# Turned attention, a compact projection, C by DMA and a scan in place over four PSUM banks, in a hybrid Mamba and attention kernel

## The chip, the cores and the metric

The kernel runs on one core of a Trainium2 chip. The metric is the device time of one launch in microseconds; three runs of the kernel before gave 15,378.24 to 15,405.87 us, median 15,403.98. A further execution was profiled, and the rows below come from it.

## The reference, cut to what matters

The input holds 32 samples of 128 channels by 64 x 22 positions, fp32. Layer 0 normalises it, runs a Mamba block over the 64 sequences of length 22 in both directions, and adds the result. Layer 1 is additive attention over the 1,408 tokens of a sample and a mixture of 8 experts with two chosen.

```python
xz = x @ in_w.T
xi, z = jnp.split(xz, 2, axis=-1)          # 256 channels each
xc = silu(conv_b + causal convolution of xi over 4 taps)
dt, Bm, Cm = jnp.split(xc @ xproj_w.T, [DT_RANK, DT_RANK + D_STATE], axis=-1)   # 8, 16, 16
dt = softplus(dt @ dt_w.T + dt_b)
h = exp(dt * A) * h + (dt * xc) * Bm       # for each of 256 x 16 states, along the sequence
y = sum over states of h * Cm
y = (y + xc * Dp) * silu(z)
...
t = tanh(f[:, :, None, :] + g[:, None, :, :] + b1)     # f = x W1[:h], g = x W1[h:]
e = exp(einsum('bija,a->bij', t, w2) + b2) * strictly_lower_triangle
out = (e / (sum_j e + 1e-10)) @ x
```

## The kernel before

**Loops.** A loop body handles one sample (32 samples, three of the bodies at the ends are partial) and overlaps it with the rest of the sample before. The 64 sequences are cut in three chunks of 22, 21 and 21 sequences (484, 462 and 462 columns), each in two directions: six units. A unit has 16 scan steps K; a step takes 16 channels x 8 states in the 128 partitions, twice (j = 0, 1) for the 16 states. So a sample has 96 steps and 192 scans.

**One step.** ScalarE writes the decay factors exp(dt * A) for both j into PSUM banks 0 and 1 (line 711), leaving out the first position of each sequence, where a zero stands for good. GpSimd multiplies the broadcast dt*u by B into DBU (line 671). VectorE scans from those two into HS in SBUF (line 1050) and multiplies HS by C, which lies in PSUM banks 2 and 3, into HC (line 1061). TensorE sums HC over states (line 857) into bank 4, and VectorE gates it (line 1073). The broadcasts of dt and dt*u (tile RR) come through DRAM: two stores a unit (line 628) and four loads of 231 KB for each pair of steps (line 640), all on SP's queue.

**One unit ahead.** While a unit is scanned, the next is prepared: convolution and its tanh (lines 869, 729, 1082); the delta projection with a folded 256 x 256 matrix w_dt (line 884), its bias and a clamp on VectorE (lines 1107, 1110), exp on ScalarE (line 735), logarithm with a table load (line 741), maximum on VectorE (line 1115), dt*u on GpSimd (line 680); B by matmuls with replicated weights w_bc and a copy (lines 893, 748). C is computed the same way (line 838) into its two banks at a unit's start, after the last product of the unit before.

**Attention and experts.** For a tile of 128 queries and a range of keys ("pass") ScalarE makes 16 tanh (line 760), TensorE sums them into scores (line 908), ScalarE takes exp (line 768), GpSimd masks the diagonal tile (line 686), TensorE transposes (line 918), VectorE copies to ET (line 1122), and TensorE multiplies by the normalised tokens XH (line 929). VectorE normalises tokens (lines 1146, 1152, 1165, 1192) and scales the result (line 1132); for the experts it ranks the router's logits (lines 1216 to 1220).

**Order.** Every engine runs a fixed list of jobs in order. A planner in the kernel (`plan`, `arrange`) gives each job an engine, a cost in us, a due time in steps and what it follows, plays the list through once, and of the ready jobs of an engine takes the one due first. Waits are semaphores. Three PSUM banks, 5 to 7, are handed out to the jobs that need one for a while; a body ends with a barrier of all engines.

## Time and profile before

| | us |
|---|---|
| median of three runs | 15,403.98 |
| profiled execution | 15,424.69 |
| its span, first to last instruction | 15,423.0 |
| VectorE idle in the span | 1,545.2 |
| moved by DMA | 1,751.31 MB, mean 114 GB/s |

Busy time is time in which an engine executes; the idle time in front of a group of instructions is put down to the one that released it. TensorE records a matmul of fp32 as two, so its counts are twice the number of calls.

### The profile page before, as it was taken

How to read it: one execution, taken by the hardware profiler on the slowest of the kernel's cores; microseconds unless marked ns; L12 is line 12 of the kernel's file. 1: busy time of each engine (PE TensorE's matmuls, PEld its weight loads, DVE VectorE, ACT ScalarE, POOL GpSimd, SP SyncE). 2: the span in 40 equal slices, each digit the busy share in tenths (PEclk: the TensorE clock that was granted, in tenths of full speed). 3: DMA queues.
4: the chain of work that ended last, by engine and by line, in shares of the span. 5: the costliest groups of instructions: out<-in, count | busy, mean ns of one | idle time of the engine just before them, and what ended most of it. 6: DMA issues, size and time to landing. Idle time of an engine off the chain costs nothing. (4 is left out here: it accounts for less than half of the span.)

```text
span 15423.0 us, 205065 instructions
## 1 busy us (share of the span) xinstructions
PE 13418.6 (87%) x65468; PEld 5769.8 (37%) x65468; DVE 13877.8 (90%) x19364; ACT 11227.7 (73%) x20814; POOL 7674.7 (50%) x4170
## 2 busy tenths in 40 slices
PE   6888888888888888888888888888888888888888
PEld 2333333333333333333333333333333333333333
DVE  7998999998999999999999989999998999889995
ACT  4777777767777677777777777777777777677776
POOL 4544455444554455555555545555544555445552
PEclk8999999999999999999999999999999999999998
DMA  4433344434343434444443434434433334333441
GB/s 119 120 114 112 114 115 121 113 113 116 112 119 114 113 115 116 115 118 114 114 115 114 120 109 116 116 115 119 116 114 112 113 115 118 112 113 114 114 119 54
DMA packets 989144, 1751.31 MB, mean 114 GB/s; under 512 B 70426, under 2 KB 967107, under 8 KB 987972
## 3 DMA queue, kind: packets, MB, share of 16 engines
q1 hardware_dynamic: 987972, 1736.82, 39.5%
q8 instruction: 596, 9.76, 0.3%
q14 instruction: 576, 4.72, 0.1%
HBM read 1527.98 MB, written 208.61 MB: 113 GB/s over the span
## 5 line engine op out<-in xcount | busy, mean ns | idle before, releaser
L671 POOL TENSOR_TENSOR DBU<-RR,BR 128x924 f32<-128x924 f32 (+1 forms) x3072 | 6712.2, 2186 | 6199.2 <-DVE HS L1050 5866.4
L1050 DVE TENSOR_TENSOR_SCAN HS<-ps,DBU 128x484 f32<-128x484 f32 (+1 forms) x6144 | 6711.1, 1120 | 568.7 <-ACT ps L711 530.2
L760 ACT ACTIVATE THS<-GR,FC 128x384 f32<-128x384 f32 (+11 forms) x10752 | 5760.2, 597 | 314.5 <-PE ps L908 282.2
L711 ACT ACTIVATE ps<-RR,aneg 128x462 f32<-128x462 f32 (+1 forms) x6144 | 3840.9, 631 | 2442.1 <-DVE HS L1050 2031.1
L1061 DVE TENSOR_TENSOR HC<-HS,ps 128x924 f32<-128x924 f32 (+1 forms) x3072 | 3467.3, 1130 | 287.5 <-PE ps L838 126.3
L857 PE MATMUL ps<-HC,sel 128*32 128x484 f32 (+1 forms) x12288 | 2933.3, 599 | 196.8 <-DVE HC L1061 196.3
L908 PE MATMUL ps<-THS,w2b 128*32 128x512 f32 (+8 forms) x21504 | 2652.3, 510 | 326.5 <-ACT THS L760 313.7
L857 PEld LDWEIGHTS ps<-HC,sel 128*32 128x32 f32 x12288 | 713.6, 114 | 1936.6 <-issue 1428.7
L869 PE MATMUL ps<-XP,w_conv 128*128 128x462 f32 (+1 forms) x3088 | 1406.5, 599 | 26.1 <-DVE G L1095 20.4
L908 PEld LDWEIGHTS ps<-THS,w2b 128*32 128x32 f32 x21504 | 548.4, 111 | 1604.8 <-ACT THS L760 869.9
L838 PE MATMUL ps<-XC,w_bc 128*128 128x462 f32 (+1 forms) x1536 | 861.7, 718 | 272.8 <-issue 193.0
L869 PEld LDWEIGHTS ps<-XP,w_conv 128*128 128x128 f32 x3088 | 577.3, 197 | 767.0 <-issue 684.9
L991 PE MATMUL ps<-ew,X3T 128*128 128x512 f32 x1408 | 796.7, 649 | 68.9 <-DVE PR L1238 28.9
L884 PE MATMUL ps<-XC,w_dt 128*128 128x462 f32 (+1 forms) x1544 | 706.2, 580 | 61.1 <-DVE XC L1082 34.0
L729 ACT ACTIVATE TH<-ps 128x462 f32<-128x462 f32 (+1 forms) x772 | 426.1, 552 | 422.9 <-PE ps L870 159.5
L893 PE MATMUL ps<-XC,w_bc 128*128 128x462 f32 (+1 forms) x1544 | 701.5, 581 | 31.5 <-ACT GR L787 25.1
L1004 PE MATMUL ps<-ident,PR 128*128 128x128 f32 x5632 | 703.6, 280 | 0.0
L680 POOL TENSOR_TENSOR SP<-DT,XC 128x462 f32<-128x462 f32 (+1 forms) x386 | 502.9, 1319 | 386.6 <-DVE DT L1115 386.6
L1004 PEld LDWEIGHTS ps<-ident,PR 128*128 128x128 f32 x5632 | 676.6, 197 | 0.0
L929 PEld LDWEIGHTS ps<-XH,ET 128*128 128x128 f32 x4224 | 524.6, 197 | 314.6 <-issue 119.0
L929 PE MATMUL ps<-XH,ET 128*128 128x129 f32 x4224 | 573.9, 287 | 73.3 <-DVE ET L1122 39.2
L838 PEld LDWEIGHTS ps<-XC,w_bc 128*128 128x128 f32 x1536 | 360.6, 247 | 711.0 <-issue 711.0
(138 smaller groups left out, 12551.9 us busy)
## 6 DMA issues: line engine op xcount, KB each, us to landing
RR<-hand SPq DMA_DIRECT2D x4096, 231.0 KB
RR<-hand SPq DMA_DIRECT2D x2056, 242.0 KB
hand<-DT SPq DMA_DIRECT2D x128, 462.0 KB, 6.1
hand<-SP SPq DMA_DIRECT2D x128, 462.0 KB, 6.3
hand<-DT SPq DMA_DIRECT2D x65, 484.0 KB, 2.9
hand<-SP SPq DMA_DIRECT2D x65, 484.0 KB, 2.9
XL<-in_x SPq DMA_DIRECT2D x33, 704.0 KB, 4.7
XB<-in_x SPq DMA_DIRECT2D x64, 256.0 KB, 5.7
```

Source lines behind the costliest of these rows:

```text
L671: pool.tensor_tensor(DBU[:, K % 2, :, 0:w], RR[:, K // 2 % 2, 1, g % 2, 0:w].unsqueeze(1).broadcast_to([P, NSH, w]), BR[:, u % 2, :, 0:w], ...
L711: act.activation(ps[:, DA_BANK + j, 0:w].rearrange("p (s v) -> p s v", v=V)[:, :, 1:V], RR[:, K // 2 % 2, 0, g % 2, 0:w].rearrange("p (s v ...
L760: act.activation(THS[:, t % RING, 0:L], GR[:, a:a + L], ACT.Tanh, bias=FC[:, 16 * it + 4 * q + r:16 * it + 4 * q + r + 1]).then_inc(th_att, 1)
L838: last = pe.matmul(ps[:, C_BANK + j, 0:w], w_bc[:, d, k, NSH + j, :], XC[:, u % 2, k, 0:w], start=(k == 0), stop=(k == H2 - 1))
L857: last = pe.matmul(ps[32 * t:32 * t + 32, Y_BANK, 0:w], sel[:, par, :], HC[:, (2 * b + i) % NHC, j, 0:w], start=False, stop=(2 * r + i) % ...
L869: pe.matmul(o, w_conv[:, d, t, h * P:(h + 1) * P], taken(d, c, t), start=(t == 0), stop=False)
L908: pe.matmul(ps[32 * q:32 * q + 32, S, 0:L], w2b[:, r, :], THS[:, (t + q) % RING, 0:L], start=(r == 0), stop=(r == 3), skip_group_check=Tru ...
L929: last = pe.matmul(ps[:, A, 0:P + 1], ET[:, jt * P:(jt + 1) * P], XH[:, jt, :], start=(jt == 0), stop=(jt == it))
L991: pe.matmul(ps[:, A, 0:4 * P], X3T[:, k * P:(k + 1) * P], ew[:, 4 * e:4 * e + 4, :].rearrange("p e n -> p (e n)"), start=True, stop=True). ...
L1004: pe.matmul(o, PR[:, e, :], ident[:, :], start=False, stop=False)
L1050: dve.tensor_tensor_scan(HS[:, K % 2, j, 0:w], ps[:, DA_BANK + j, 0:w], DBU[:, K % 2, j, 0:w], 0.0, ALU.mult, ALU.add).then_inc(scan_done, 1)
L1061: dve.tensor_tensor(HC[:, K % NHC, :, 0:w], HS[:, K % 2, :, 0:w], ps[:, C_BANK:C_BANK + NSH, 0:w], ALU.mult).then_inc(hc_done, 1)
```

## The change

- **Scan in place.** Decay factors go to four PSUM banks, two for even and two for odd steps; the exponential covers whole rows. The scan writes its result over them. The product reads it there, with C from a new SBUF tile CR. HS goes.
- **Sequence starts.** After dt*u is made, GpSimd writes 1e25 at the first position of each sequence of dt, so that the decay factor there becomes 0. Both stores of dt and dt*u follow the second dt*u.
- **Compact projection.** One matmul pair gives the 40 rows dt, B, C; ScalarE copies them to CP, with a row of ones under them. The delta projection is one matmul of 41 rows, bias included. B and C are stored to DRAM (job bs) and loaded back broadcast to 128 partitions (jobs bl and cl, two loads each), one unit ahead, in two buffers.
- **Softplus.** ScalarE writes |d| and relu(d) from PSUM, then exp(-|d|) and ln(1 + .); GpSimd adds. Bias, clamp and maximum on VectorE go.
- **Turned attention.** A pass takes a tile of 128 keys and a block of up to 512 queries, so scores come out with keys in the partitions. Exponentials stay in a long tile EX that the sum reads directly; transposes, their copy and ET go. Number of passes (21 a sample) and columns are as before.
- **Moved from VectorE to GpSimd.** The normalisations xh and x3n, the layer-norm weight (ow), and three of the ranking's operations; the ranking is one comparison, the three on GpSimd and a reduction. yn adds from PSUM directly.
- **Start.** w_dt and CP are first set by memset, and two loads into w_dt wait for that.

```diff
-        w_bc = sb("w_bc", [P, DIRS, H2, 2 * NSH, P])
-        w_dt = sb("w_dt", [P, DIRS, H2, 2 * P])
+        w_cp = sb("w_cp", [P, DIRS, H2, RANK + 2 * STATE])
+        w_dt = sb("w_dt", [CPR, DIRS, 2 * P])
+        CP = sb("CP", [CPR, CW])
-        HS = sb("HS", [P, 2, NSH, CW])
+        CR = sb("CR", [P, 2, NSH, CW])
-        EX = sb("EX", [P, 2, PW])
-        ET = sb("ET", [P, TOK])
+        EX = sb("EX", [P, (BLOCKS[2][0] + 1) * PW + P * 6])
-        DA_BANK, C_BANK, Y_BANK = 0, 2, 4
+        DA_BANK, Y_BANK = 0, 4
+        NEVER = 1e25
...
+        late_loads = [(w_dt[0:RANK, :, :], dt_wT.rearrange("d r n -> r d n")), (w_dt[CPN:CPR, :, :], dt_b.unsqueeze(0))]
...
+            passes = [(1, kt) for kt in range(CUT, 7)] + [(2, kt) for kt in range(NT)] if prev else []
+            if cur:
+                passes += [(0, kt) for kt in range(3)] + [(1, kt) for kt in range(CUT)]
...
-                            add(("exp", K, j), "act", 0.58, K - 0.6 + 0.3 * j, K >= 1 and ("scan", K - 1, j) or None,
+                            add(("exp", K, j), "act", 0.58, K - 1.0 + 0.3 * j, K >= 2 and ("con", K - 2) or None,
-                        add(("c", u), "pe", 3.8, NG * u - 0.5, u and ("con", NG * u - 1) or None, u and ("x3", u, 1) or None)
-                        add(("sp", u, h), "dve", 0.57, at + 9 + 0.2 * h, ("l", u))
+                        add(("sp", u, h), "pool", 1.3, at + 9.6 + 0.2 * h, ("l", u), h and ("sp", u, 0) or None)
+                    add(("cp1", u), "pe", 1.9, at + 6, ("x3", u, 1), frees=("cp2", u))
+                    add(("bs", u), "sp", 1.5, at + 7.5, ("cp2", u), not first and u >= 2 and ("con", NG * (u - 2)) or None)
+                    add(("bl", u), "sp", 3.0, at + 11.5, ("bs", u), not first and u >= 2 and ("dbu", NG * (u - 1) - 1) or None)
+                    add(("cl", u), "sp", 3.0, at + 13, ("bl", u), not first and u >= 2 and ("con", NG * (u - 1) - 1) or None)
+                    add(("l", u), "act", 3.0, at + 9, ("e", u, 1))
...
+                        if what in ("bl", "cl"):
+                            sp.wait_ge(st_bc, 16 * (u - U0 + 1))
+                            if not first and u >= 2:
+                                sp.wait_ge(dbu_done if what == "bl" else hc_done, NG * (u - 1))
+                            for j in range(NSH):
+                                row = SS * j + (STATE if what == "cl" else 0)
+                                sp.dma_start((BR if what == "bl" else CR)[:, u % 2, j, 0:w],
+                                             hand_bc[u % 2, row:row + SS, 0:w].unsqueeze(1).broadcast_to([SS, DL, w])
...
+                        if what == "sp":
+                            pool.tensor_tensor(DT[:, h, 0:w], DT[:, h, 0:w], SP[:, h, 0:w], ALU.add).then_inc(dt_done, 1)
...
+                            if h == H2 - 1:
+                                pool.wait_ge(du_ready, i + 1)
+                                pool.memset(DT[:, :, 0:w].rearrange("p h (s v) -> p h s v", v=V)[:, :, :, 0:1], NEVER).then_inc(dt_marked, 1)
...
-                            if K >= 1:
-                                act.wait_ge(scan_done, NSH * (K - 1) + j + 1)
-                            act.activation(ps[:, DA_BANK + j, 0:w].rearrange("p (s v) -> p s v", v=V)[:, :, 1:V],
-                                           RR[:, K // 2 % 2, 0, g % 2, 0:w].rearrange("p (s v) -> p s v", v=V)[:, :, 1:V],
-                                           ACT.Exp, scale=aneg[:, d, HALF * hb + 2 * t + par, j:j + 1]).then_inc(da_ready, 1)
+                            if K >= 2:
+                                act.wait_ge(hc_done, K - 1)
+                            act.activation(ps[:, DA_BANK + K % 2 * NSH + j, 0:w], RR[:, K // 2 % 2, 0, g % 2, 0:w], ACT.Exp,
+                                           scale=aneg[:, d, HALF * hb + 2 * t + par, j:j + 1]).then_inc(da_ready, 1)
+                            act.activation(CP[0:CPN, 0:w], ps[0:CPN, bank_of[("cp1", u)], 0:w], ACT.Copy).then_inc(cp_ready, 1)
+                            act.activation(SP[:, h, 0:w], o, ACT.Abs)
+                            act.activation(DT[:, h, 0:w], o, ACT.Relu).then_inc(dt_in, 1)
+                            act.activation(SP[:, h, 0:w], SP[:, h, 0:w], ACT.Exp, scale=-1.0).then_inc(e_done, 1)
...
-                            for jt in range(it + 1):
-                                last = pe.matmul(ps[:, A, 0:P + 1], ET[:, jt * P:(jt + 1) * P], XH[:, jt, :],
-                                                 start=(jt == 0), stop=(jt == it))
+                            for kt in range(it + 1):
+                                at = place_of(b, kt) + P * (it - max(kt, BLOCKS[b][0]))
+                                last = pe.matmul(ps[:, A, 0:P + 1], EX[:, at:at + P], XH[:, kt, :], start=(kt == 0),
+                                                 stop=(kt == it))
...
-                                if K >= 2:
-                                    dve.wait_ge(hc_done, K - 1)
                             dve.wait_ge(da_ready, NSH * K + j + 1)
-                            dve.tensor_tensor_scan(HS[:, K % 2, j, 0:w], ps[:, DA_BANK + j, 0:w], DBU[:, K % 2, j, 0:w], 0.0,
-                                                   ALU.mult, ALU.add).then_inc(scan_done, 1)
+                            a = ps[:, DA_BANK + K % 2 * NSH + j, 0:w]
+                            dve.tensor_tensor_scan(a, a, DBU[:, K % 2, j, 0:w], 0.0, ALU.mult, ALU.add).then_inc(scan_done, 1)
-                            dve.tensor_tensor(HC[:, K % NHC, :, 0:w], HS[:, K % 2, :, 0:w], ps[:, C_BANK:C_BANK + NSH, 0:w],
+                            dve.tensor_tensor(HC[:, K % NHC, :, 0:w], ps[:, DA_BANK + K % 2 * NSH:DA_BANK + K % 2 * NSH + NSH, 0:w], CR[:, u % 2, :, 0:w],
                                               ALU.mult).then_inc(hc_done, 1)
-                            dve.tensor_scalar(DT[:, h, 0:w], ps[:, bank_of[("dt1", u, h)], 0:w], dtb[:, d, h:h + 1], None,
-                            dve.tensor_scalar(SP[:, h, 0:w], DT[:, h, 0:w], 80.0, None, ALU.min).then_inc(tm_ready, 1)
-                            dve.tensor_tensor(DT[:, h, 0:w], DT[:, h, 0:w], SP[:, h, 0:w], ALU.max).then_inc(dt_done, 1)
-                            dve.tensor_copy(ET[:, a:b], ps[:, bank_of[("turn", p)], 0:b - a]).then_inc(et_ev, 1)
```

## Rows read from the trace of the kernel before

**Rows 1.** The page, part 1: busy time, share and instructions of each engine.

```profile
PE 13418.6 (87%) x65468; PEld 5769.8 (37%) x65468; DVE 13877.8 (90%) x19364; ACT 11227.7 (73%) x20814; POOL 7674.7 (50%) x4170
```

**Rows 2.** Window view of one loop body: length, busy PE, PEld, DVE, ACT, POOL.

```profile
5000.00:5461.00 461.00, 404.14 (x1988) 175.94 (x1982) 421.57 (x583) 337.15 (x626) 231.53 (x125) 0.95 0.40 113
```

**Rows 3.** VectorE by line: names, shapes, count, busy us, mean ns, idle before, releasers.

```profile
L1050 DVE TENSOR_TENSOR_SCAN HS<-ps,DBU 128x484 f32<-128x484 f32 (+1 forms) x6144 | 6711.1, 1120 | 568.7 <-ACT ps L711 530.2 <-POOL DBU L671 37.3
L1061 DVE TENSOR_TENSOR HC<-HS,ps 128x924 f32<-128x924 f32 (+1 forms) x3072 | 3467.3, 1130 | 287.5 <-PE ps L838 126.3 <-issue 89.7 <-DVE HS L1050 1.7
...
L1107 DVE TENSOR_SCALAR DT<-ps,dtb 128x462 f32<-128x462 f32 (+1 forms) x386 | 266.1, 689 | 2.5 <-PE ps L884 2.5
...
L1110 DVE TENSOR_SCALAR SP<-DT 128x462 f32<-128x462 f32 (+1 forms) x386 | 357.9, 927 | 13.2
...
L1115 DVE TENSOR_TENSOR DT<-DT,SP 128x462 f32<-128x462 f32 (+1 forms) x386 | 254.7, 700 | 3.8 <-ACT SP L741 2.6
...
L1122 DVE COPY ET<-ps 128x384 f32<-128x384 f32 (+3 forms) x672 | 379.2, 564 | 124.7 <-PE ps L918 121.9
...
L1132 DVE SCALAR_TENSOR_TENSOR T<-ps,rc,T 128x128 f32<-128x128 f32 x352 | 123.6, 351 | 12.3
...
L1146 DVE SCALAR_TENSOR_TENSOR YN<-OB,rs,lnw 128x128 f32<-128x128 f32 x352 | 223.7, 692 | 1.1 <-POOL rs L692 1.1
...
L1152 DVE TENSOR_TENSOR T<-YN,ps 128x512 f32<-128x512 f32 (+1 forms) x96 | 61.6, 642 | 11.7 <-PE ps L949 8.5
...
L1165 DVE TENSOR_SCALAR XH<-T,mv,rs 128x128 f32<-128x128 f32 x352 | 156.7, 505 | 0.7 <-POOL rs L692 0.7
...
L1192 DVE TENSOR_SCALAR X<-T,mv,rs 128x128 f32<-128x128 f32 x352 | 132.4, 434 | 14.7 <-DMA out<-X 12.3 <-POOL rs L692 2.2
...
L1217 DVE TENSOR_TENSOR PR<-LG 128x256 f32<-128x256 f32 (+1 forms) x96 | 101.2, 1054 | 0.0
...
L1219 DVE TENSOR_TENSOR PR<-PR 128x256 f32<-128x256 f32 (+1 forms) x96 | 38.7, 403 | 3.3
```

**Rows 4.** VectorE by line and form, the two forms of the scan.

```profile
L1050 DVE TENSOR_TENSOR_SCAN HS<-ps,DBU 128x462 f32<-128x462 f32 x4096 | 4412.8, 1105 | 375.0 <-ACT ps L711 370.4 <-POOL DBU L671 3.5
...
L1050 DVE TENSOR_TENSOR_SCAN HS<-ps,DBU 128x484 f32<-128x484 f32 x2048 | 2298.4, 1151 | 193.7 <-ACT ps L711 159.8 <-POOL DBU L671 33.8
```

**Rows 5.** ScalarE by line, over the whole span.

```profile
L729 ACT ACTIVATE TH<-ps 128x462 f32<-128x462 f32 (+1 forms) x772 | 426.1, 552 | 422.9 <-PE ps L870 159.5 <-DVE G L1095 146.4 <-PE ps L876 116.2
...
L741 ACT ACT_TABLE_LOAD x193 | 247.6, 1283 | 3.4
L735 ACT ACTIVATE SP<-SP 128x462 f32<-128x462 f32 (+1 forms) x386 | 228.6, 592 | 433.0 <-DVE SP L1110 433.0
...
L748 ACT ACTIVATE BR<-ps 128x462 f32<-128x462 f32 (+1 forms) x386 | 207.8, 547 | 6.7 <-PE ps L893 5.3
```

**Rows 6.** ScalarE by line and form, the two forms of the exponential.

```profile
L711 ACT ACTIVATE ps<-RR,aneg 128x441 f32<-128x441 f32 x4096 | 2532.1, 624 | 1263.6 <-DVE HS L1050 1251.2 <-DMA RR<-hand 1.2
...
L711 ACT ACTIVATE ps<-RR,aneg 128x462 f32<-128x462 f32 x2048 | 1308.8, 643 | 1178.4 <-DVE HS L1050 779.9 <-issue 360.4 <-PEq L1271 27.7
```

**Rows 7.** TensorE by line, over the whole span.

```profile
L838 PE MATMUL ps<-XC,w_bc 128*128 128x462 f32 (+1 forms) x1536 | 861.7, 718 | 272.8 <-issue 193.0 <-DVE HC L1061 58.3 <-PEq L1271 21.5
...
L884 PE MATMUL ps<-XC,w_dt 128*128 128x462 f32 (+1 forms) x1544 | 706.2, 580 | 61.1 <-DVE XC L1082 34.0 <-DVE DT L1107 26.5 <-ACT X L811 0.6
...
L893 PE MATMUL ps<-XC,w_bc 128*128 128x462 f32 (+1 forms) x1544 | 701.5, 581 | 31.5 <-ACT GR L787 25.1 <-DVE ET L1122 6.5
...
L918 PE MATMUL ps<-ident,EX 128*128 128x128 f32 x2112 | 377.2, 291 | 88.6 <-POOL EX L686 51.2 <-DVE DT L1107 24.0 <-issue 5.9
```

**Rows 8.** GpSimd by line, over the whole span.

```profile
L671 POOL TENSOR_TENSOR DBU<-RR,BR 128x924 f32<-128x924 f32 (+1 forms) x3072 | 6712.2, 2186 | 6199.2 <-DVE HS L1050 5866.4 <-issue 255.4 <-DMA RR<-hand 40.5
L680 POOL TENSOR_TENSOR SP<-DT,XC 128x462 f32<-128x462 f32 (+1 forms) x386 | 502.9, 1319 | 386.6 <-DVE DT L1115 386.6
```

**Rows 9.** One line's instructions, shortest, median and longest in ns.

```profile
L1110 DVE TENSOR_SCALAR SP<-DT x386: 401/414/2007, 68.3 to 15196.2; 128x462 f32<-128x462 f32 x128, 128x484 f32<-128x484 f32 x65
```

432 lines of the change are left out of this document (225 added, 207 removed).

## The prediction

> **What bounds the kernel now.** I read the busy line of the page first [rows 1]. VectorE is busy 13,877.8 us of a span of 15,423.0, so it stands idle for 1,545.2 us. TensorE is close behind (13,418.6), ScalarE has 4,195 us of idle time (15,423.0 less 11,227.8), GpSimd half the span. The window view of one loop body in the steady part [rows 2] says that this is so everywhere and not an average over unlike stages: of 461 us VectorE works 421.6, TensorE 404.1, ScalarE 337.2, GpSimd 231.5. A body is one sample and holds 96 scan steps, so a step takes 4.80 us, of which 4.39 are VectorE work.
>
> Then the groups of VectorE by line [rows 3]. A step is two scans (1.120 each) and one product with C (1.130), 3.37 us; the other 1.0 us of VectorE work is spread over small operations. Their idle columns show what ends last: the scan waits 530.2 us for ScalarE's exponentials, the product 126.3 us for the C matmuls of line 838, the copy of line 1122 121.9 us for the transposes. ScalarE's own idle time in front of its exponentials is mostly a wait for the scan (1,251.2 and 779.9 us) [rows 6], which is the shape of one engine holding up the others. So work taken off VectorE should show in the time nearly one for one, until ScalarE or TensorE is met.
>
> **VectorE, what goes** [rows 3]. Lines 1107, 1110 and 1115 (bias, clamp and maximum of the softplus) leave: 266.1 + 357.9 + 254.7 = 878.7 us. Line 1122, the copy of the turned scores, leaves: 379.2. Lines 1165 and 1192 (two normalisations) go to GpSimd: 156.7 + 132.4 = 289.1. Of the ranking, lines 1217 and 1219 and a twin of 1219 at line 1218 leave: 101.2 + 38.7 + 38.6 = 178.5; one comparison and the reduction stay. Lines 1146 and 1152 (223.7 + 61.6) become 352 operations of 128 columns with one PSUM input, as line 1132 is: 123.6; saved 161.7. Sum 1,887.2, and VectorE is left with 11,990.6. Part of what goes is waiting for GpSimd: line 1110 has a median of 414 ns and a mean of 927, with a longest of 2,007 [rows 3, 9], about the length of GpSimd's product of line 671 [rows 8]. That some of it returns on another two-input operation can be; below 100 us, not added.
>
> **The scan's new output.** It now writes the PSUM bank that it reads. No row has VectorE writing PSUM at length. The nearest are a VectorE operation with its source in PSUM (line 1107, 689 ns) and one all in SBUF (line 1115, 700 ns) at the same 462 or 484 columns [rows 3]: the place makes no difference there. I take 0, with bounds of -0.03 and +0.07 us a scan, about six times the difference of those two rows upwards: -180 to +430 us over 6144 scans. The product reads one PSUM and one SBUF operand before and after, only with the roles changed: 0. The Trainium skill (VectorE: DVE Perf Modes, Specifications and the section on the TRN2 errata) says that VectorE sits closer to SBUF and charges a PSUM source 62 cycles of 0.96 GHz more than an SBUF source; carried over to the output that is, as an estimate, 65 ns a scan or 397 us. The rows do not show that difference for sources; no row shows it for an output.
>
> **ScalarE.** The exponential now covers whole rows, 462 for 441 columns. The two forms, 624 ns and 643 ns, differ by 19 ns for 21 columns [rows 6], so each of the 6144 grows by about 19 ns: +117. Line 748, the copy of B, goes: -207.8; one copy of the compact projection per unit comes, 193 of 0.54: +104. The softplus now needs |d| and relu(d) from PSUM, 772 operations like line 729 at 552 ns [rows 5]: +426. The attention's hyperbolic tangents keep their number and their columns (336 a sample, 126,720 columns, by counting the passes in both versions). Sum 11,227.8 + 117 - 208 + 104 + 426 = 11,667. The wait of line 735 for the clamp, 433.0 us [rows 5], goes with the clamp. Table loads: 193 stand before the logarithm [rows 5]. Copy runs between them without one of its own; whether Abs and Relu do, no row shows. I take 0; two more loads of 1.283 us a unit would be 495 us of ScalarE. The Trainium skill (ScalarE: Activation LUTs, Table sets) says that relu, abs and copy are in every set, which makes it 0.
>
> **TensorE.** A matmul is two records: lines 893 and 884 have 772 matmuls each, 0.91 us apiece [rows 7]. C (861.7), B (701.5), the old delta projection (706.2) and the transposes (377.2) go, 2,646.6; 386 matmuls of the compact projection and 386 of the delta come at 0.91, 702. TensorE falls to 11,474. The C matmuls also stood at a unit's start with VectorE waiting behind them: 126.3 us of VectorE's idle go [rows 3].
>
> **GpSimd and the queue of SP.** GpSimd gets the softplus sum, 386 at the 1,319 ns of line 680 [rows 8], 509 us; 704 normalisations of 128 columns, 288 small ones for the ranking, 96 products with the layer-norm weight and 193 short memsets. No row has these forms; lines 671 and 680 fall by 0.87 us from about 938 to 470 columns, so 128 columns come to 0.3 to 0.7, and I take 0.5, 0.8, 1.3 and 0.2: 352 + 230 + 125 + 39. Sum 8,930, two thirds of the new span, so it does not bound by volume. But its queue is in order, and behind the two sums, the two products of line 680 and the memset (5.5 us) wait the 2.19 us product of line 671 and then the scan. From the end of scan K-3 to scan K pass three products and four scans, 7.9 us; the burst and two of line 671 need 5.5 + 4.4 = 9.9. A stall of 0 to 2 us a unit; I take 0.8 for 192 units: 150 us, bounds 0 and 400. SP gets five more issues a unit beside some 32, one store and four loads. B is loaded behind the store, C behind B, and both stand ahead of later loads of the broadcasts; GpSimd lost only 40.5 us to those loads in all [GpSimd's row of line 671, rows 8], so I take 0, up to 200.
>
> **VectorE's idle time after.** 126 (C) and 125 (the copy) go from the 1,545. The 530 behind the exponentials is the uncertain term. With four banks the exponential of step K may start after the product of K-2, one scan earlier, so it is covered by two scans and a product (3.37 us) and not by one scan and a product (2.25). The logarithm holds ScalarE for two table loads and two activations, 2 x 1.283 + 2 x 0.59 = 3.75 us [rows 5]; with an exponential of 0.64 behind it that overran the old cover by 2.1 us a unit (about 400 of the 530) and overruns the new one by 1.0 (about 200). Against this ScalarE's spare time falls from 1.25 us a step to 0.5. I take 650, bounds 250 and 1,150. The rest of the idle time, 764 us (the end of each body, the ends of the program, the experts' matmuls), I leave as it is.
>
> **Sum.** 11,991 + 764 + 650 + 150 = 13,555 us, and about 45 for the longer chain at the program's start, where two loads now wait for a memset: 13,600. The profiled execution took 15,424.69 us, its span 15,423.0; the median of the runs is 15,403.98, 0.13% lower, and I leave that out. It is 11.8% less.
>
> **Rivals.**
> 1. ScalarE joins as a bound. For it: 11,667 of busy time is 86% of 13,600, and it has new work in the same place as the logarithm (four operations, 2.2 us). Against: its idle time that is not a wait for VectorE is 4,195 less 2,031 and 433, 1,731 us, so by itself it ends near 13,400. If each unit loses 3.5 us there and not 1.0, that is 500 more on the scan: 14,100, and up to 14,350 with the slow scan output. Chance 0.22.
> 2. The stalls vanish. The wait for exponentials falls to 250, GpSimd's to 0: 11,991 + 764 + 250 = 13,005 to about 13,350. Chance 0.16.
> 3. The road from the softplus to the next unit becomes the bound: logarithm, four GpSimd operations, both stores behind the last of them, load. It has about six steps of room, some 25 us, and needs 3.75 + 5.5 + two or three products of line 671 + store and load. If it is late by 5 us a unit: +960, 14,560. Against: the loads cost almost nothing now. Chance 0.07.
> 4. Slower. Reading and writing one bank in one instruction costs the scan a further cycle per column. The two forms of the scan differ by 46 ns for 22 columns [rows 4], 2.09 ns a column; a third beat of 1.05 ns over 469 columns is 0.49 us, 3,010 us over all scans: 16,600. It decides from (15,424 - 13,600) / 6144 = 0.30 us a scan on. Against: at two beats a column there is one for the read and one for the write. Chance 0.05.
> 5. The order that the planner writes out wastes what is freed, no change within 0.2% (what a measurement of this kernel can tell from none). Chance 0.01.
>
> **Numbers.** The forecast, 13,350 to 13,900, has 0.49. The range 13,050 to 14,350 takes in rivals 1 and 2 and the bounds of the scan's output and leaves out 0.13. Faster 0.94, same 0.01, slower 0.05.
>
> **What would show it.** The scan's mean within 1.09 to 1.19 us at 462 or 484 columns; VectorE's busy time 11,900 to 12,200; ScalarE's 11,550 to 11,800 with 193 loads before the logarithm; TensorE's near 11,500 and GpSimd's near 8,900. In the idle columns: no wait for C matmuls, the scan's wait for exponentials 250 to 1,150, its wait for line 671's product 40 to 400. Wrong would be a scan above 1.3 us, more table loads, or a scan waiting over 1,200 us for ScalarE.

## The result, and the profile after

The changed kernel takes 14,580.27 us (median of 4 runs, 14,570.76 to 14,594.12) against 15,404.92 of the kernel before (median of 4): a ratio of 0.9453, 95% interval 0.9438 to 0.9468. It is 5.5% faster where 11.8% were forecast, and it lies 230 us above the upper end of the range. The rows below are of an execution of 14,594.12 us with a span of 14,592.3.

The page of the changed kernel, part 1:

```profile
PE 12037.0 (82%) x60268; PEld 4924.2 (34%) x60268; DVE 12280.7 (84%) x16437; ACT 11453.1 (78%) x21393; POOL 8912.5 (61%) x5847
```

Against [rows 1], VectorE works 1,597 us less, but the span fell by 831 only. Its idle time went from 1,545 to 14,592.3 - 12,280.7 = 2,311.6 us. So half of what was freed turned up again as idle time. GpSimd is where the forecast had it (8,930), and ScalarE is 214 us below it (11,667).

The window view of one loop body of the changed kernel (now 436 us long), columns as in [rows 2]:

```profile
5000.00:5436.00 436.00, 364.51 (x1834) 148.22 (x1833) 374.41 (x497) 348.66 (x649) 268.18 (x177) 0.93 0.46 135
```

In [rows 2] VectorE had 39 us of idle time in a body, ScalarE 124, TensorE 57. Now they have 62, 87 and 71. None of the three is full, and no other is near.

VectorE by line in the changed kernel, columns as in [rows 3]:

```profile
L1151 DVE TENSOR_TENSOR_SCAN ps<-ps,DBU 128x484 f32<-128x484 f32 (+1 forms) x6144 | 6749.1, 1129 | 1322.5 <-ACT ps L824 1078.0 <-POOL DBU L774 236.0
L1161 DVE TENSOR_TENSOR HC<-ps,CR 128x924 f32<-128x924 f32 (+1 forms) x3072 | 3478.6, 1133 | 86.7 <-PE ps L968 8.4
...
L1173 DVE TENSOR_TENSOR G<-ps,G 128x462 f32<-128x462 f32 (+1 forms) x384 | 243.9, 635 | 95.2 <-PE ps L968 95.2
...
L1224 DVE SCALAR_TENSOR_TENSOR T<-YN,rs,ps 128x128 f32<-128x128 f32 x352 | 99.5, 343 | 128.5 <-PE ps L1050 128.5
...
L1243 DVE TENSOR_SCALAR FC<-FC,b1c 128x64 f32<-128x64 f32 (+1 forms) x96 | 86.4, 900 | 3.4
...
L1134 DVE BATCH_NORM_STATS2 st<-OB 128x6 f32<-128x128 f32 x352 | 77.2, 280 | 91.0 <-ACT OB L898 91.0
L1277 DVE SCALAR_TENSOR_TENSOR LP<-RK,LP 128x32 f32<-128x32 f32 (+1 forms) x96 | 73.3, 763 | 3.3
...
L1281 DVE TENSOR_TENSOR LP<-LP,MX 128x32 f32<-128x32 f32 (+1 forms) x96 | 56.2, 586 | 3.3
L1206 DVE TENSOR_SCALAR rc<-ps 128x1 f32<-128x1 f32 x352 | 53.5, 152 | 173.1 <-PE ps L1030 170.5
```

The scan in place costs 1,129 ns where it cost 1,120 [rows 3]: the new output is free within 9 ns. The wait for C is gone. The scan's wait for the exponential is 1,078.0 us where it was 530.2, its wait for GpSimd 236.0 where it was 37.3. Behind them stand waits that were small before: line 1206 for the attention's sum (170.5, where its twin in the kernel before waited 53.0), line 1224 for the matmuls of line 1050 (128.5, was 8.5), the statistics of line 1134 for ScalarE (91.0, was 7.6).

ScalarE and GpSimd by line in the changed kernel, same columns:

```profile
L882 ACT ACTIVATE THS<-GR,FC 128x512 f32<-128x512 f32 (+6 forms) x10752 | 5800.5, 597 | 244.3 <-PE ps L1016 130.6 <-issue 72.5 <-DVE FC L1243 24.5
L824 ACT ACTIVATE ps<-RR,aneg 128x484 f32<-128x484 f32 (+1 forms) x6144 | 3850.4, 643 | 1600.5 <-DVE HC L1161 1059.8 <-issue 344.3 <-DMA RR<-hand 177.1
...
L871 ACT ACT_TABLE_LOAD x193 | 247.6, 1283 | 3.5
...
L860 ACT ACTIVATE DT<-ps 128x462 f32<-128x462 f32 (+1 forms) x386 | 214.3, 555 | 0.0
L859 ACT ACTIVATE SP<-ps 128x462 f32<-128x462 f32 (+1 forms) x386 | 212.6, 551 | 115.4 <-PE ps L1003 115.0
```

```profile
L774 POOL TENSOR_TENSOR DBU<-RR,BR 128x924 f32<-128x924 f32 (+1 forms) x3072 | 6698.7, 2184 | 3902.2 <-DVE ps L1151 3117.5 <-DMA RR<-hand 499.8 <-issue 253.6
L781 POOL TENSOR_TENSOR DT<-DT,SP 128x462 f32<-128x462 f32 (+1 forms) x386 | 449.2, 1181 | 450.4 <-ACT SP L871 450.4
L788 POOL TENSOR_TENSOR SP<-DT,XC 128x462 f32<-128x462 f32 (+1 forms) x386 | 448.5, 1183 | 0.0
...
L742 POOL TENSOR_SCALAR XH<-T,mv,rs 128x128 f32<-128x128 f32 x352 | 275.8, 794 | 10.1 <-PE ps L1030 6.4
```

The exponential of step K waits 1,059.8 us for the product of step K-2, while the scan of step K waits 1,078.0 us for the exponential: each waits for the other, in turn. GpSimd's product waits 499.8 us for its loads of dt*u where it waited 40.5 [rows 8].

How that happens shows in the timeline of the longest of these waits in the sampled body, in the changed kernel. Line 882 is the attention's tanh, lines 859 to 871 are the softplus, line 890 is the attention's exponential, line 664 stores dt and dt*u, line 694 loads them (columns: start, length, engine, line, operation, count, idle before):

```profile
5105.11 1.25 ACT L824 ACTIVATE ps<-RR,aneg 128x484 f32<-128x484 f32 x2 [1.28 <-DVE HC L1161]
...
5106.31 1.32 ACT L882 ACTIVATE THS<-GR,FC 128x512 f32<-128x512 f32 x2
...
5107.53 0.54 ACT L859 ACTIVATE SP<-ps 128x462 f32<-128x462 f32 x1
...
5107.97 0.54 ACT L860 ACTIVATE DT<-ps 128x462 f32<-128x462 f32 x1
...
5108.40 0.72 ACT L882 ACTIVATE THS<-GR,FC 128x512 f32<-128x512 f32 x1
...
5109.01 0.58 ACT L865 ACTIVATE SP<-SP 128x462 f32<-128x462 f32 x1
...
5109.49 1.94 ACT L882 ACTIVATE THS<-GR,FC 128x512 f32<-128x512 f32 x3
...
5111.00 2.23 DVE L1161 TENSOR_TENSOR HC<-ps,CR 128x968 f32<-128x968 f32 x2
5111.33 0.54 ACT L859 ACTIVATE SP<-ps 128x462 f32<-128x462 f32 x1
5111.77 0.54 ACT L860 ACTIVATE DT<-ps 128x462 f32<-128x462 f32 x1
5112.34 0.59 ACT L865 ACTIVATE SP<-SP 128x462 f32<-128x462 f32 x1
...
5112.95 1.28 ACT L871 ACT_TABLE_LOAD   x1
...
5114.24 1.07 ACT L871 ACTIVATE SP<-SP 128x462 f32<-128x462 f32 x2
...
5115.22 0.26 ACT L933 ACTIVATE X<-ps 128x128 f32<-128x128 f32 x1
...
5115.49 1.28 ACT L890 ACT_TABLE_LOAD   x1
...
5116.78 0.69 ACT L890 ACTIVATE EX<-ps,b2c 128x512 f32<-128x512 f32 x1
...
5117.37 3.16 ACT L882 ACTIVATE THS<-GR,FC 128x512 f32<-128x512 f32 x5
...
5119.73 0.37 SPq L664 DMA_DIRECT2D hand<-DT  x1
...
5120.43 0.65 ACT L824 ACTIVATE ps<-RR,aneg 128x484 f32<-128x484 f32 x1
...
5121.18 2.31 DVE L1151 TENSOR_TENSOR_SCAN ps<-ps,DBU 128x484 f32<-128x484 f32 x2 [7.96 <-ACT ps L824]
...
5125.98 8.65 SPq L694 DMA_DIRECT2D RR<-hand  x8
...
5135.73 4.29 POOL L774 TENSOR_TENSOR DBU<-RR,BR 128x924 f32<-128x924 f32 x2 [6.30 <-DMA RR<-hand]
```

VectorE ends its products at 5113.2, so the banks are free by then at the latest. ScalarE is in the middle of a run of softplus and attention work that goes without a pause from its last decay factors, ended at 5106.4, to the next at 5120.43: its list holds them only there. Eleven tanh instructions of the attention are 7.1 us of that run. The scan waits 7.96 us. ScalarE is not full over the body (349 of 436 us), yet it is the last one here. The dt of this unit is stored at 5119.73; the loads for the next unit go out from 5125.98, and GpSimd's product that needs them starts at 5135.73 after a wait of 6.30 us: that is rival 3's road, 20 us long from the end of the logarithm.

### The profile page after: what moved, and what is told of

Same layout as the page of the kernel before. It is cut to its first block and busy times, and to the rows that moved or that the text cites. A ratio compares the mean times of both kernels' runs of the same rounds, so it can differ in the third digit from the quotient of the medians.

```text
span 14592.3 us, 193647 instructions
## 1 busy us (share of the span) xinstructions
PE 12037.0 (82%) x60268; PEld 4924.2 (34%) x60268; DVE 12280.7 (84%) x16437; ACT 11453.1 (78%) x21393; POOL 8912.5 (61%) x5847
## 5 line engine op out<-in xcount | busy, mean ns | idle before, releaser
L774 POOL TENSOR_TENSOR DBU<-RR,BR 128x924 f32<-128x924 f32 (+1 forms) x3072 | 6698.7, 2184 | 3902.2 <-DVE ps L1151 3117.5
L1151 DVE TENSOR_TENSOR_SCAN ps<-ps,DBU 128x484 f32<-128x484 f32 (+1 forms) x6144 | 6749.1, 1129 | 1322.5 <-ACT ps L824 1078.0
L882 ACT ACTIVATE THS<-GR,FC 128x512 f32<-128x512 f32 (+6 forms) x10752 | 5800.5, 597 | 244.3 <-PE ps L1016 130.6
L824 ACT ACTIVATE ps<-RR,aneg 128x484 f32<-128x484 f32 (+1 forms) x6144 | 3850.4, 643 | 1600.5 <-DVE HC L1161 1059.8
L1161 DVE TENSOR_TENSOR HC<-ps,CR 128x924 f32<-128x924 f32 (+1 forms) x3072 | 3478.6, 1133 | 86.7 <-PE ps L968 8.4
L781 POOL TENSOR_TENSOR DT<-DT,SP 128x462 f32<-128x462 f32 (+1 forms) x386 | 449.2, 1181 | 450.4 <-ACT SP L871 450.4
L1030 PE MATMUL ps<-XH,EX 128*128 128x129 f32 x4224 | 614.6, 301 | 99.5 <-POOL EX L799 54.6
L1030 PEld LDWEIGHTS ps<-XH,EX 128*128 128x128 f32 x4224 | 554.0, 209 | 247.6 <-issue 137.4
L1041 PE MATMUL ps<-w_fo,G 128*128 128x128 f32 x2816 | 415.8, 317 | 243.2 <-issue 204.3
L987 PE MATMUL ps<-XP,w_z 128*128 128x462 f32 (+1 forms) x772 | 465.5, 692 | 141.6 <-ACT DT L860 84.8
L1290 DVE TENSOR_TENSOR PR<-ps,LP 128x512 f32<-128x512 f32 x704 | 475.3, 679 | 48.4 <-PE ps L1092 39.6
```

Source lines behind the costliest of these rows:

```text
L774: pool.tensor_tensor(DBU[:, K % 2, :, 0:w], RR[:, K // 2 % 2, 1, g % 2, 0:w].unsqueeze(1).broadcast_to([P, NSH, w]), BR[:, u % 2, :, 0:w], ...
L824: act.activation(ps[:, DA_BANK + K % 2 * NSH + j, 0:w], RR[:, K // 2 % 2, 0, g % 2, 0:w], ACT.Exp, scale=aneg[:, d, HALF * hb + 2 * t + pa ...
L882: act.activation(THS[:, t % RING, 0:width(p, q)], GR[:, start_of(p, q):edges(p)[1]], ACT.Tanh, bias=FC[:, 16 * kt + 4 * q + r:16 * kt + 4 ...
L1030: last = pe.matmul(ps[:, A, 0:P + 1], EX[:, at:at + P], XH[:, kt, :], start=(kt == 0), stop=(kt == it))
L1151: dve.tensor_tensor_scan(a, a, DBU[:, K % 2, j, 0:w], 0.0, ALU.mult, ALU.add).then_inc(scan_done, 1)
L1161: dve.tensor_tensor(HC[:, K % NHC, :, 0:w], ps[:, DA_BANK + K % 2 * NSH:DA_BANK + K % 2 * NSH + NSH, 0:w], CR[:, u % 2, :, 0:w], ALU.mult) ...
```

## The experiments

Each is the changed kernel with the edit shown. The middle column is the ratio to the kernel before with its interval, the last what it gained over the changed kernel, (0.9453 - ratio) x 15,405 us. The interval of such a gain is some 45 us to either side, worked out from those of the two ratios. The lists of e2, e10, e11, e12, e14 and e15 are those of the changed kernel; in all other runs the planner's input differs, so it draws up new ones.

| | median us | ratio | gain, us |
|---|---|---|---|
| e1_old_cover | 14,536.37 | 0.9418 (0.9393 to 0.9442) | 54 |
| e2_no_log_table | 14,292.07 | 0.9256 (0.9233 to 0.9279) | 303 |
| e3_loads_ahead | 14,543.47 | 0.9429 (0.9404 to 0.9453) | 37 |
| e4_exp_first | 14,651.39 | 0.9489 (0.9466 to 0.9513) | -55 |
| e5_measured_costs | 14,658.44 | 0.9492 (0.9472 to 0.9511) | -60 |
| e6_norms_back | 14,748.76 | 0.9551 (0.9531 to 0.9570) | -151 |
| e7_scan_to_sbuf | 15,491.95 | 1.0033 (1.0021 to 1.0044) | -894 |
| e8_costs_exp_chain | 14,799.19 | 0.9580 (0.9560 to 0.9600) | -196 |
| e9_due_only | 14,707.10 | 0.9521 (0.9500 to 0.9541) | -105 |
| e10_half_sums | 14,513.01 | 0.9400 (0.9378 to 0.9422) | 82 |
| e11_half_product | 14,296.87 | 0.9257 (0.9236 to 0.9277) | 302 |
| e12_half_dbu | 14,419.23 | 0.9336 (0.9314 to 0.9358) | 180 |
| e13_softplus_dve | 14,496.85 | 0.9391 (0.9375 to 0.9407) | 96 |
| e14_half_tanh | 14,221.65 | 0.9211 (0.9195 to 0.9226) | 373 |
| e15_no_log_half_product | 13,963.73 | 0.9047 (0.9032 to 0.9062) | 625 |
| e16_softplus_dve_lists | 14,599.09 | 0.9462 (0.9445 to 0.9480) | -14 |
| e17_half_product_replanned | 14,126.77 | 0.9148 (0.9131 to 0.9165) | 470 |
| e18_unit_earlier | 14,306.17 | 0.9263 (0.9246 to 0.9280) | 293 |

**Is the longer cover of the exponential worth anything?** e1 makes it wait for the scan before, as in the kernel before.

```diff
-  add(("exp", K, j), "act", 0.58, K - 1.0 + 0.3 * j, K >= 2 and ("con", K - 2) or None,
+  add(("exp", K, j), "act", 0.58, K - 0.6 + 0.3 * j, K >= 2 and ("con", K - 2) or None, K >= 1 and ("scan", K - 1, j) or None,
...
+  if K >= 1:
+      act.wait_ge(scan_done, NSH * (K - 1) + j + 1)
```

> Undoes one part: the exponential of step K waits again for scan K-1 of its own half, as before, on top of the product of K-2; its due time in the planner is the old one (K - 0.6). The four banks, the scan in place and all else stay. Theory L (ScalarE's written order makes the scan's wait: long rows of other work between two exponentials, mainly around the logarithm): the earlier release is worth about one scan, 1.1 us, in each of some 14 waits a body, so 32 x 14 x 1.1 = about 500 us are lost: 15,050 to 15,150, the wait of the scan for ScalarE near 1,500. Theory B (ScalarE is short of time altogether, 78% busy with waits it can't avoid): the release time matters little, under 150 us lost, 14,580 to 14,730. The prediction's step (cover grows from 2.25 to 3.37 us) wants at least 192 x 1.1 = 210 us.

The scan's wait for ScalarE rises only from 1,078.0 to 1,248.2 us, and the time is, if anything, lower. Together with the list drawn up for it, the earlier release that four banks allow is worth nothing here. e9 keeps the new release and moves only the due time to K - 0.6: 105 us slower than the change and 159 slower than e1, outside what either theory named. Since the lists of e1 and e9 differ too, the pair does not part the release from the luck of a list.

> Only the due time of the exponential is the old one, K - 0.6, the release (product of K-2) stays the new one. It parts the two edits of e1_old_cover, which was 44 us faster than the change. If the earlier release is worth 1.1 us a wait, this kernel is 150 to 500 us faster than e1_old_cover: 14,040 to 14,390. If the release is worth nothing because other waits take its place (theory C), it stays within 60 us of it: 14,480 to 14,600.

**Does the logarithm's stretch cost what the forecast said?** e2 leaves out the logarithm (an exponential stands in its place), and with it the table loads.

```diff
-  act.activation(SP[:, h, 0:w], SP[:, h, 0:w], ACT.Ln, bias=1.0).then_inc(sp_ready, 1)
+  act.activation(SP[:, h, 0:w], SP[:, h, 0:w], ACT.Exp, bias=1.0).then_inc(sp_ready, 1)
```

> The logarithm of the softplus is replaced by an exponential, which leaves the logarithm out of what is computed; both table loads of each unit go (2 x 193 x 1.283 = 495 us of ScalarE), the written order of all engines stays. Theory L: each run around the logarithm is 2.57 us shorter; of the six units of a body three or four show a wait behind it, so 32 x 3.5 x 2.57 = about 290 us come back: 14,290 (14,200 to 14,380), and the scan's wait for ScalarE falls from 1,078 to about 790. Theory B (ScalarE's time counts one for one wherever it is taken): the whole 495 come back, 14,085. Theory Q (the scan waits because loads sit behind the store of B and C in SP's queue): under 100 us.

ScalarE's busy time falls by 527 us, the scan's wait to 788.3, the time by 303. So table loads explain a part, and 788 us of waiting stay without them.

**Do the five new issues on SP hold up the loads?** e3 tells the planner that the store of B and C takes 6.0 us to land, so that their loads are put later in SP's list.

```diff
-  put(events, (now + lag[e], next(tick), 1, e, k))
+  put(events, (now + (6.0 if k[0] == "bs" else lag[e]), next(tick), 1, e, k))
```

> Only SP's written order changes: the planner counts 6.0 us instead of 2.0 for the store of B and C to land, so 4 loads of the broadcasts of dt and dt*u come ahead of the loads of B, which wait for that store. Theory Q (SP stands 758 us waiting for that store, 3.9 us each of 193 times, with loads behind it; the waits of GpSimd and ScalarE for loads grew to 500 and 177 us from it, and those make dbu and the exponentials late): the GpSimd wait for loads falls under 250, ScalarE's under 80, the scan's wait for GpSimd from 236 to about 100, and 150 to 400 us come back: 14,200 to 14,430. Theory L: loads are late where nobody needs them yet, the time stays within 60 us of 14,580.

What SP's queue waits for at that line, in the changed kernel and then in e3:

```profile
SPq L680 <- DMA hand_bc<-CP: 758.0, 193, 8.9
```

```profile
SPq L680 <- DMA hand_bc<-CP: 101.4, 67, 2.8
```

The wait falls by 657 us, and the time by 37, within the two intervals. SP's wait was real and cost nearly nothing. But GpSimd's wait for its loads of dt*u did not fall with it, 584.7 us after 499.8, so e3 does not say what those late loads cost.

**Can the list be mended?** e4 puts the exponentials four steps ahead in ScalarE's list, e5 gives the planner measured costs, e8 both in a milder form.

```diff
-  add(("exp", K, j), "act", 0.58, K - 1.0 + 0.3 * j, K >= 2 and ("con", K - 2) or None,
-      fresh and ("load", K // 2, 0) or None, j == 1 and ("exp", K, 0) or None)
+  add(("exp", K, j), "act", 0.58, K - 4.0 + 0.3 * j, K >= 2 and ("con", K - 2) or None,
+      fresh and ("load", K // 2, 0) or None, ("exp", K, 0) if j else K >= 1 and ("exp", K - 1, 1) or None)
```

> The planner's due time of the exponential is K - 4.0 instead of K - 1.0, and the exponentials follow each other in order, so ScalarE takes one as soon as it is free of what it waits for in the planner's play, ahead of attention and softplus work. The order of all engines changes with it. Theory L: the waits of the scan for ScalarE shrink from 1,078 to 600 to 800 us, the time to 14,200 to 14,400. Theory B: attention work is only pushed behind, the scan's wait moves to other places, 14,500 to 14,700.

> The planner's costs are set to what the trace of the changed kernel shows, and nothing else: logarithm job 3.8 us for 3.0, normalisations on GpSimd 0.8 a tile for 0.45, the power jobs 1.0, sums and products of the softplus on GpSimd 1.2, stores of dt 5.0 and of B and C 4.0 us to land for 2.0. Theory P (the waits come from lists written for other durations; the work is balanced enough to run tighter): 150 to 400 us come back, 14,180 to 14,430. Theory C (each list has its jobs in a fair order, the waits come from chains between engines that no order hides, now that VectorE has less to do in between): within 80 us of 14,580.

> The costs of e5_measured_costs, with the exponentials one step earlier due (K - 2.0) and in order among themselves. Theory P: the scan's wait for ScalarE falls under 700 us and the time to 14,100 to 14,350. Theory C: what the scan gains appears as waits of the other operations, as in e4_exp_first; 14,500 to 14,700.

All three are slower, e4 by 55 us, little more than the intervals allow, e8 by 196 us. The scan in e4, from VectorE by line:

```profile
L1151 DVE TENSOR_TENSOR_SCAN ps<-ps,DBU 128x484 f32<-128x484 f32 (+1 forms) x6144 | 6711.2, 1127 | 1047.3 <-POOL DBU L774 566.8 <-ACT ps L824 476.0
```

And what GpSimd waits for in e4:

```profile
POOL DBU L774 <- DMA RR<-hand: 1097.2, 356, 12.6
```

The wait for exponentials more than halves, as meant, and the wait for GpSimd takes its place: GpSimd waits 1,097.2 us for its loads instead of 499.8, which fits a softplus pushed back behind the exponentials. Which wait stands in front of the scan can be chosen. The two together even fell, from 1,314.0 to 1,042.8 us, and yet VectorE's idle time rose from 2,311.6 to 14,668.8 - 12,257.9 = 2,410.9 us: the rest came up in front of other lines, such as the product's wait for TensorE (101.9 us after 8.4).

**What are the parts of the change worth?** e6 gives the two normalisations back to VectorE. e7 lets the scan write SBUF (into HC) and makes the product there.

```diff
-  add(("xh", i), "pool", 0.45 * nt, at + 6 + late, ...
+  add(("xh", i), "dve", 0.3 * nt, at + 6 + late, ...
-  add(("x3n", m), "pool", 0.45 * nt, at + 1, ...
+  add(("x3n", m), "dve", 0.3 * nt, at + 1, ...
...
```

The operations themselves move to VectorE with these two lines.

> Undoes one part: the normalisations xh and x3n run on VectorE again (704 operations of some 340 ns and their waits for the shared port, +240 to 290 us of busy time), GpSimd loses 551 us. If VectorE's volume bounded the time as the prediction's sum has it, the time rises by 240 to 290 us: 14,820 to 14,870. Theory C: GpSimd's 0.80 us for each where VectorE needs 0.34 lengthens the chain from the statistics to the transposes by 1.8 us a block of four (TensorE waited 167 us for it, and the scans' product of line 774 sits behind it), so the time stays within 100 us of 14,580.

VectorE gets 482 us of work more, and the time rises by 151: 0.31 per microsecond.

```diff
-  dve.tensor_tensor_scan(a, a, DBU[:, K % 2, j, 0:w], 0.0, ALU.mult, ALU.add).then_inc(scan_done, 1)
+  dve.tensor_tensor_scan(HC[:, K % NHC, j, 0:w], a, DBU[:, K % 2, j, 0:w], 0.0, ALU.mult, ALU.add).then_inc(scan_done, 1)
...
-  dve.tensor_tensor(HC[:, K % NHC, :, 0:w], ps[:, DA_BANK + K % 2 * NSH:DA_BANK + K % 2 * NSH + NSH, 0:w], CR[:, u % 2, :, 0:w],
+  dve.tensor_tensor(HC[:, K % NHC, :, 0:w], HC[:, K % NHC, :, 0:w], CR[:, u % 2, :, 0:w],
...
```

The scan then also waits until HC is free.

> Undoes one part: the scan writes to SBUF again (straight into HC), the product then has both operands in SBUF (HC and CR) and works in place; four banks for the decay factors and their release stay. The prediction's step (output place costs 0, -0.03 to +0.07 us a scan): the scan's mean stays within 1.09 to 1.15 us. The product with two SBUF operands meets GpSimd's product, which holds the port for 2.16 us, as the clamp of line 1110 did before (414 ns median, 927 mean): 3072 products wait up to 2 us each, their mean rises from 1.13 to between 1.5 and 2.3 us, and the time by 1,000 to 3,500 us: 15,600 to 18,000. If the two do not meet, 14,580.

VectorE's lines in e7, and then GpSimd's:

```profile
L1153 DVE TENSOR_TENSOR_SCAN HC<-ps,DBU 128x484 f32<-128x484 f32 (+1 forms) x6144 | 6702.4, 1119 | 1263.4 <-ACT ps L824 932.8 <-POOL DBU L774 280.6 <-issue 41.5
L1163 DVE TENSOR_TENSOR HC<-HC,CR 128x924 f32<-128x924 f32 (+1 forms) x3072 | 4448.9, 1448 | 81.7
```

```profile
L774 POOL TENSOR_TENSOR DBU<-RR,BR 128x924 f32<-128x924 f32 (+1 forms) x3072 | 8449.2, 2754 | 3172.7 <-DVE HC L1153 2589.3 <-issue 255.8 <-DMA RR<-hand 234.8
```

The scan costs 1,119 ns into SBUF and 1,129 into PSUM. But a product with both inputs in SBUF costs 1,448 ns instead of 1,133, and GpSimd's product beside it 2,754 instead of 2,184. All of the change's gain is gone. VectorE has 1,010.8 us more of work, GpSimd 2,122.5, and the time rises by 894, 0.88 for each microsecond of VectorE. C in SBUF pays only because the scan's result is in PSUM; in the forecast that stood as "only with the roles changed: 0".

**What does each engine give back?** These leave half of one kind of work out and keep every list: e10 half of the state sums on TensorE, e11 the product for the second eight states (the sums read the first half twice), e12 GpSimd's product for them (both scans read the first half), e14 half of the columns of each attention tanh.

```diff
e10:
-  for j in range(NSH):
+  for j in range(NSH - 1, NSH):
e11:
-  dve.tensor_tensor(HC[:, K % NHC, :, 0:w], ps[:, DA_BANK + K % 2 * NSH:DA_BANK + K % 2 * NSH + NSH, 0:w], CR[:, u % 2, :, 0:w],
+  dve.tensor_tensor(HC[:, K % NHC, 0, 0:w], ps[:, DA_BANK + K % 2 * NSH, 0:w], CR[:, u % 2, 0, 0:w],
e12:
+  pool.tensor_tensor(DBU[:, K % 2, 0, 0:w], RR[:, K // 2 % 2, 1, g % 2, 0:w],
+                     BR[:, u % 2, 0, 0:w], ALU.mult).then_inc(dbu_done, 1)
...
e14:
+  act.activation(THS[:, t % RING, 0:width(p, q) // 2], GR[:, start_of(p, q):start_of(p, q) + width(p, q) // 2], ACT.Tanh,
```

> TensorE leaves out the sums over the first eight states (half of the 12,288 records of line 968, 1,450 us of its busy time); all waits and lists stay. Theory C says that TensorE's list is one of the chains (VectorE waits 545 us for it, ScalarE 1,300 us): 20 to 45% of the 1,450 come back, 290 to 650 us: 13,930 to 14,290. If TensorE is merely waiting on the others, as in the prediction, under 100 us.

> VectorE multiplies only the first eight states by C (462 or 484 columns for 924 or 968, so 3072 operations of 0.64 us for 1.13, 1,500 us of busy time), the second half of the sum over states is made of the same half; all waits and lists stay. If VectorE's volume still bounds as in the prediction's sum, nearly all comes back: 1,300 to 1,500, 13,080 to 13,280. Theory C (VectorE, ScalarE and TensorE share the bound; 168 of 482 us came through in e6_norms_back): 35 to 65%, 530 to 980 us: 13,600 to 14,050.

> GpSimd forms the product dt*u*B only for the first eight states, and both scans read that half (3072 operations of about 1.18 us for 2.18, 3,080 us of its busy time). Theory C without GpSimd as a bound (236 us of direct waits of the scan for it, and its list behind the softplus): 150 to 350 us come back: 14,230 to 14,430. If GpSimd were a bound: over 900 us.

> ScalarE makes only the first half of the columns of each of the 10,752 hyperbolic tangents of the attention (some 196 columns fewer each at 0.84 ns, about 1,770 us of its busy time); the other half stays zero from the start. All lists, waits and the sums over them stay. If ScalarE's volume is the bound (theory S), 50 to 70% come back: 890 to 1,240 us, 13,340 to 13,690. If it is only the runs around the logarithm that hurt (theory L), under 350 us: above 14,230.

| taken away | busy less, us | time less, us | share |
|---|---|---|---|
| e11, VectorE | 12,280.7 - 10,875.1 = 1,405.6 | 302 | 0.21 |
| e14, ScalarE | 11,453.1 - 9,856.1 = 1,597.0 | 373 | 0.23 |
| e2, ScalarE's logarithm stretch | 526.5 | 303 | 0.58 |
| e10, TensorE | 12,037.0 - 11,471.0 = 566.0 | 82 | 0.14 |
| e12, GpSimd | 8,912.5 - 5,847.9 = 3,064.6 | 180 | 0.06 |

VectorE by line in e11:

```profile
L1151 DVE TENSOR_TENSOR_SCAN ps<-ps,DBU 128x484 f32<-128x484 f32 (+1 forms) x6144 | 6771.0, 1131 | 1893.8 <-ACT ps L824 1549.5 <-POOL DBU L774 339.6
L1161 DVE TENSOR_TENSOR HC<-ps,CR 128x462 f32<-128x462 f32 (+1 forms) x3072 | 1976.6, 644 | 101.9 <-PE ps L968 23.5
```

The product is half as long, and the scan waits 471 us more for ScalarE. Four engines, and none gives its time back one for one. Nor is the price the same for every piece of an engine's work: on ScalarE it is 0.58 at the logarithm and 0.23 at the tanh, on VectorE 0.21 for the product taken away, 0.31 for the normalisations added in e6, and 0.88 for the work added in e7, where GpSimd was slowed too. e15 joins e2 and e11:

> e2_no_log_table and e11_half_product together (the logarithm is left out, only the first eight states are multiplied by C). Alone they brought 288 and 284 us. If the two chains lie one behind the other, the sum, about 570: 14,010. If they bound jointly (each hides the other), clearly more, 750 to 1,100: 13,480 to 13,830.

It gains 625 us, the sum of the two being 605. Two edits on two engines add up; with one bound over the whole body the second would have been worth nothing or nearly all of its volume.

**Where is the rest?** e13 moves |d| and relu(d) from ScalarE to VectorE (two operations on 462 columns), e16 adds the edits of e1 and e3, e18 adds to e13 only that each unit is prepared two steps earlier.

```diff
e13:
-  act.activation(SP[:, h, 0:w], o, ACT.Abs)
-  act.activation(DT[:, h, 0:w], o, ACT.Relu).then_inc(dt_in, 1)
+  link(dve.tensor_scalar(DT[:, h, 0:w], o, 0.0, None, ALU.max))
+  dve.scalar_tensor_tensor(SP[:, h, 0:w], DT[:, h, 0:w], -2.0, o, ALU.mult, ALU.add).then_inc(dt_in, 1)
e18:
-  at = 0 if first else NG * (u - 1)
+  at = 0 if first else NG * (u - 1) - 2
```

In e13 the planner counts these operations to VectorE, at 1.2 us for 1.1.

> Undoes one part: relu(d) and -|d| are made by VectorE from PSUM (two operations of 0.62 to 0.69 us each, 386 times, about +500 us), ScalarE loses its 772 operations (-427 us). With the prices of the runs so far (58% of ScalarE's time came through in e2, 19% of VectorE's in e11): -248 + 95 = 150 us faster, 14,430 (14,350 to 14,520). By the prediction's sum, in which VectorE's volume bounds, it would be 500 us slower, 15,080.

> e13_softplus_dve with the two list edits that were faster alone, e1_old_cover (-44 us) and e3_loads_ahead (-37 us). If such gains add, 14,350; if the list edits are luck of one list against another, anywhere between 14,300 and 14,600. Either way faster than the kernel before, and the candidate to beat the change.

> The kernel e13_softplus_dve (14,497 us) with every due time of a unit's preparation two steps (some 9 us) earlier, so that stores and loads of the next unit have more room; nothing else changes. Theory 'road' (rival 3 of the prediction, softplus to store to load to next unit sets the end at the start of units): 14,250 to 14,400 us, the product of line 774 waits less for its loads of dt*u. Theory 'chains elsewhere': the time stays within the scatter of changes of the list, 14,400 to 14,650 us, with the scan's wait for exponentials about as before (1,000 to 1,250).

The page of e13 and then of e18, part 1:

```profile
PE 12072.0 (83%) x60268; PEld 5017.4 (35%) x60268; DVE 12782.9 (88%) x17209; ACT 11103.3 (77%) x20621; POOL 8906.6 (61%) x5847
```

```profile
PE 11993.1 (84%) x60268; PEld 4897.9 (34%) x60268; DVE 12743.2 (89%) x17209; ACT 11107.2 (78%) x20621; POOL 8942.7 (63%) x5847
```

The scan in e13 and then in e18, from VectorE by line:

```profile
L1141 DVE TENSOR_TENSOR_SCAN ps<-ps,DBU 128x484 f32<-128x484 f32 (+1 forms) x6144 | 6747.3, 1129 | 755.8 <-ACT ps L824 603.2 <-POOL DBU L774 143.5
```

```profile
L1141 DVE TENSOR_TENSOR_SCAN ps<-ps,DBU 128x484 f32<-128x484 f32 (+1 forms) x6144 | 6735.4, 1128 | 640.7 <-ACT ps L824 547.3 <-POOL DBU L774 90.8
```

What GpSimd waits for in e13 and then in e18:

```profile
POOL DBU L774 <- DMA RR<-hand: 623.3, 209, 5.9
```

```profile
POOL DBU L774 <- DMA RR<-hand: 336.6, 110, 6.3
```

e13 puts 502 us of work back on the engine with the most of it and is 96 us faster: VectorE's idle time falls from 2,312 to 1,708 us. e16, with the edits of e1 and e3 that had gained 54 and 37 us on the change, is 109 us slower than e13, so such gains don't carry over from one list to another. e18 gains 197 us more (0.0128 of 15,405) in the range that its road theory named, 14,250 to 14,400, and its rows agree in direction: GpSimd's wait for the loads of dt*u is nearly halved, and the scan's two waits fall from 603.2 and 143.5 to 547.3 and 90.8. VectorE's idle time is 14,304.3 - 12,743.2 = 1,561 us, that of the kernel before. e18 beats both kernels: 7.4% less than before, 2.0% less than the change. Some of the 197 us may be the luck of another list, since seven other edits that change only order and waits moved the time by -196 to +54 us (e1, e3, e4, e5, e8 and e9 against the change, e16 against e13); how much is open.

e17 is e11 with the planner told of the shorter product, so that all lists are drawn up for it.

```diff
-  add(("con", K), "dve", 1.07, K + 0.8, ("scan", K, 1), ...
+  add(("con", K), "dve", 0.58, K + 0.8, ("scan", K, 1), ...
```

> Left out: the product with C for the second eight states of every step, as in e11_half_product; new is only that the planner's cost of the product is 0.58 in place of 1.07, so every engine's list is drawn up again for the shorter product. e11 kept the lists and gave back 284 us of 1,406 us of VectorE work taken away. Theory 'lists': the lists are fitted to a product of 1.1 us, and drawn up again they let most of the freed time through: 13,500 to 14,000 us, the scan's wait for exponentials well below the 1,549.5 of e11. Theory 'chains': the round from product to exponential to scan and the ends of the bodies make the time whatever the list: 14,150 to 14,450 us, as e11 within the scatter of about 150 us that other changes of the list alone have shown, VectorE idle about 3,400 again.

It lies between the theories, 23 us below the lower end of "chains". The lists drawn up again return 168 us more, 470 of 1,406, a third. Yet the scan's wait for exponentials rose, from 1,549.5 to 1,955.0 us, where the theory 'lists' wanted it well below, and other new lists have moved the time by as much as 168 us. So a better fit of the lists isn't shown to be what helped, and two thirds of the freed time stay away with lists drawn up anew.

Of the eighteen runs, e1, e6, e7, e8, e9, e11, e14 and e17 came out outside every range named for them beforehand, e14 by 8 us, e11 by 247.

## Why the prediction was wrong, by its steps

The span came out 992 us above 13,600. VectorE's busy time accounts for 290 (12,280.7 against 11,990.6), its idle time for 703 (2,311.6 against 764 + 650 + 150 + 45 = 1,609).

- **The step that failed is the one in the opening part, "work taken off VectorE should show in the time nearly one for one, until ScalarE or TensorE is met".** Of the change itself 831 of 1,597 us came through, 0.52; e6 returns 0.31 a microsecond and e11 0.21. It is no fixed price, as the 0.88 of e7 shows. The 90% of [rows 1] and the even window of [rows 2] were read as a bound. They are also what one sees when several engines at 73 to 90% hand each other work through lists of fixed order, each being last in turn. The Trainium skill (Perfetto Trace Analysis, Identifying the Most-Contended Engine) says to find the bottleneck by the busy share and to work on that engine first; by that rule VectorE, at 84%, was still the one, and e11 shows what a microsecond of it was worth.
- **"The rest of the idle time, 764 us ..., I leave as it is".** All idle time outside the two named terms is 2,311.6 - 1,078.0 - 236.0 = 998 us, with 170.5, 128.5 and 91.0 in front of lines whose twins had 53.0, 8.5 and 7.6. With the 45 of the start in it the forecast had 809, so 189 of the miss.
- **The exponentials' wait, 650 with bounds 250 and 1,150.** Measured 1,078.0: inside, and 428 of the miss. Its working was wrong: the cover of "3.37 us" against "2.25" was to halve the stall of the logarithm, and e1, with its own list, is no slower without it. What the longest wait of the sampled body shows in its place is how long ScalarE's list runs without a decay factor, 14.1 us in the timeline above (5106.4 to 5120.4), of which two table loads and the logarithms are 3.6. e2, without the loads, gains 303 us and takes 290 off the wait.
- **GpSimd, 150 with bounds 0 and 400.** Measured 236.0, 86 of the miss. Its busy time hit (8,912.5 against 8,930), though by terms that erred both ways: the two-input operations cost 1.18 us where 1.32 stood, the normalisations 0.79 where 0.5.
- **VectorE's volume, -1,887.2.** The rows of the lines do fall by about 1,770: the router's small operations at lines 1277, 1281 and 1243 grew from 172, 189 and 729 ns to 763, 586 and 900, and the scan by 9. But the busy line fell by 1,597. The rows overlap (their sum before is about 14,600 us, the busy line 13,877.8), so 173 us of the rows never stood in the busy time. The subtraction mixed the two.
- **The scan's output at 0 with bounds -0.03 and +0.07.** Right: 9 ns more in the change, and 10 ns less in e7, which writes SBUF. Its working was weak: the means of lines 1107 and 1115, 689 and 700 ns, are close because the second holds long instances. By the medians, 693 and 641 ns, the operation from PSUM takes 52 ns more, and the two are different operations. The forecast carried the extra cycles for a PSUM source in the Trainium skill (VectorE: DVE Perf Modes, the section on the TRN2 errata) over to the output, as an estimate of 65 ns; these rows do not show that for the output. Rival 4 falls with it; what it says of two beats, one for the read and one for the write, no run shows. "0" for the product was right in number, and e7 shows what it hung on.
- **ScalarE 11,667, loads 193.** The loads are right, and Abs and Relu cost 551 and 555 ns and no load of their own. The busy time is 11,453.1, 214 less: the exponentials grew from 631 to 643 ns and their line by 9.5 us where 117 stood, and here too the rows grew by more (375 us) than the busy line (225).
- **TensorE 11,474.** Measured 12,037.0. The rows fell by 1,623 us and the busy line by 1,382, so 241 of the 563 are again rows that overlap. The rest is slower matmuls: the granted clock was 0.915 where it was 0.942, the convolution's matmuls take 616 ns instead of 599, and the new ones of line 1003 1.10 us apiece (426.1 / 386) where 0.91 stood.
- **Rivals.** Rival 1 came nearest in place and in price: it put 500 us more on the scan's wait for ScalarE, and 428 came. Of its two reasons, ScalarE's volume and the new work beside the logarithm, the first is weak, as e14 takes 1,597 us from ScalarE for 373. The second fits e13, which takes that work away: the scan's wait falls from 1,078.0 to 603.2 us, the time only by 96. Its top of 14,350 was added up wrong: 14,100 and the 430 of a slow scan output make 14,530. Rival 3, given 0.07, named 14,560: the time came out there, but the road alone isn't shown to be its cause. Two steps more of room for it, given to e13, were worth at most 197 us, against a miss of 992. The two rivals were taken as alternatives, while e15 shows that savings at the logarithm and on VectorE add.
- **Marks.** "A scan waiting over 1,200 us for ScalarE" was named as wrong and did not come. GpSimd's busy time and the two waits lie at their marks; VectorE's (12,280.7 against 12,200 at most), ScalarE's (11,453.1 against 11,550 at least) and TensorE's (12,037.0 against 11,500) do not. The idle time as a whole was not among the marks, and it was most of the miss.

Open remain how the 2,312 us split between the round from product to exponential to scan, the road through DRAM, and the lists' fit. e2 and e15 show the stretch at the logarithm to be a part; e18 and e17 point to the road and to the lists, with gains of a size that new lists alone have also moved the time by.

## What to carry to other kernels

Before counting freed work as saved time, check with one cheap experiment what a microsecond of that engine is worth: halve its largest operation and see what comes back. Where every engine runs a fixed list and three of them are over 70% busy, expect only a part of it (here 0.14 to 0.58 of what was taken away), look for the longest stretch of one engine's list that holds none of the work that the others wait for, and move the work that lies on the road to the next tile earlier or to the engine that has its result soonest, even if that engine is the busiest. One new list proves little where other new lists move the time by 1%. Subtract from an engine's busy time only what the busy line contains, not sums of its rows.

## What the runs showed of the hardware

- **Two inputs in SBUF.** VectorE's 128 x 924 product with both inputs in SBUF took 1,448 ns against 1,133 with one in PSUM, and GpSimd's product beside it 2,754 against 2,184 (e7). The Trainium skill (SBUF — State Buffer, SBUF: two separate sides) says that a VectorE instruction with two SBUF inputs and a GpSimd instruction that reads SBUF exclude each other for whole instructions. The rows agree in direction: both products grew together, though GpSimd's had not changed. The small operation of line 1277, with two SBUF inputs, went from 172 to 763 ns with the change. Its longest instance went from 193 to 2,207 ns, about one GpSimd product of line 774 (2,184); no experiment parts that cause from others.
- **TensorE with half of its sums gone ran at a lower clock.** With half of the state sums gone (e10) the mean granted clock, of stretches at 2.4 and at 1.2 GHz, is 0.861 instead of 0.915, and the sums that stay take 646 ns instead of 604. Of 1,190 us of these rows' busy time that went, 566 came off TensorE's total.
- **Place of a scan's output.** PSUM or SBUF, 1,129 or 1,119 ns.
